# Last attention: minima of two units made independent, and VectorE copying one turned unit in six

### What is the reference?

```python
scale = 1.0 / np.sqrt(hd).astype(np.float32)
q = jnp.transpose(q * scale, (0, 2, 1, 3))
...
q = _fq_sym(q, axis=-1)
k = _fq_sym(k, axis=-1)
v = _fq_sym(v, axis=2)
attn = jnp.einsum('bhqd,bhkd->bhqk', q, k)
attn = jax.nn.softmax(attn.astype(jnp.float32), axis=-1)
attn = _fq_unsigned(attn, axis=-1)
...
x = x + _L3_xattn_ref(_layernorm(x, axis=-1), ctx_2048, L3_xattn_Wq, L3_xattn_bq, L3_xattn_Wkv, L3_xattn_bkv, L3_xattn_Wp, L3_xattn_bp)
```

### What does the change do?

In `attend3` each unit now has its own reduction: the scores are multiplied by the negative step, and the result is a minimum that starts from a constant. GpSimd's step takes the smaller of the two minima and adds the constant; the exponential negates its input. The wait of the second unit's reduction for the first one's is gone. `DR` goes from 16 to 6, so that VectorE copies units 5, 11, 17 and so on. `qkv3` writes the negative steps only. In `gqa` VectorE makes the rotation tables after its first statistics, not ahead of them. In `xatt2` GpSimd's residual (`keep`) of a tile is made one iteration later than before, ahead of the next tile's `rstd`, and after the tile's normalisation.

```diff
@@ -873,14 +873,15 @@
         def _(dve):
             half = GD // 2
             cos, sin = w("cos"), w("sin")
-            for m, name in enumerate(("qn", "kn")):
-                wn = w(name)
-                nc.vector.tensor_tensor(rot[:, 2 * m, 0:half], cos, wn[:, 0:half], ALU.mult)
-                nc.vector.tensor_tensor(rot[:, 2 * m, half:], cos, wn[:, half:], ALU.mult)
-                nc.vector.scalar_tensor_tensor(rot[:, 2 * m + 1, 0:half], sin, -1.0, wn[:, half:], ALU.mult, ALU.mult)
-                last = nc.vector.tensor_tensor(rot[:, 2 * m + 1, half:], sin, wn[:, 0:half], ALU.mult)
-            last.then_inc(s["tables"], 1)
-            dve.wait_ge(s["tables"], 1)
+
+            def tables():
+                for m, name in enumerate(("qn", "kn")):
+                    wn = w(name)
+                    nc.vector.tensor_tensor(rot[:, 2 * m, 0:half], cos, wn[:, 0:half], ALU.mult)
+                    nc.vector.tensor_tensor(rot[:, 2 * m, half:], cos, wn[:, half:], ALU.mult)
+                    nc.vector.scalar_tensor_tensor(rot[:, 2 * m + 1, 0:half], sin, -1.0, wn[:, half:], ALU.mult, ALU.mult)
+                    last = nc.vector.tensor_tensor(rot[:, 2 * m + 1, half:], sin, wn[:, 0:half], ALU.mult)
+                last.then_inc(s["tables"], 1)
 
             def stats(t):
                 j = t % 2
@@ -910,6 +911,8 @@
 
             def rope(t):
                 j = t % 2
+                if t == 0:
+                    dve.wait_ge(s["tables"], 1)
                 dve.wait_ge(s["k_copied"], t + 1)
                 dve.wait_ge(s["q_copied"], t * 4 + 4)
                 nc.vector.tensor_reduce(nq[:, j, 0], rb[:], X, ALU.add).then_inc(s["summed"], 1)
@@ -959,6 +962,8 @@
                 at(norm, i + 3)
                 at(sums, i)
                 at(scale, i + 3)
+                if i == -2:
+                    tables()
                 at(rope, i + 2)
                 at(stats, i + 4)
 
@@ -1690,6 +1695,7 @@
                 nc.gpsimd.tensor_tensor(sm[:, t % 2, 1:2], sm[:, t % 2, 0:1], k["neg_half"][:], ALU.pow).then_inc(s["rstd"], 1)
 
             def keep(t):
+                pool.wait_ge(s["normed"], t + 1)
                 x_ready(pool, t)
                 if t >= XB:
                     pool.wait_ge(s["y"], t - XB + 1)
@@ -1708,8 +1714,8 @@
             for i in range(-6, B):
                 at(rms, i + 2)
                 at(squares, i + 3)
+                at(keep, i + 5)
                 at(rstd, i + 6)
-                at(keep, i + 6)
                 if i == -5:
                     clear_spent(nc, k)
 
@@ -2286,7 +2292,7 @@
         s = semaphores(nc, k, "qkv3_", """
             padded weights_next x_loaded0 x_loaded1 x_loaded2 x_loaded3 c_loaded0 c_loaded1 c_loaded2 c_loaded3
             e_loaded0 e_loaded1 e_loaded2 e_loaded3 q_stored0 q_stored1 stats mean var rstd normed xT_psum xT qk_psum qk amax step_max recip
-            divided rounded q_step n_step q_placed kq k_hi k_r1 k_mid k_r2 k_lo v_psum v v_part v_range v_all v_scale v_recip v_divided v_done
+            divided rounded n_step q_placed kq k_hi k_r1 k_mid k_r2 k_lo v_psum v v_part v_range v_all v_scale v_recip v_divided v_done
             qT_psum qT kT_psum kT""")
         QP = k["psum"][:, 0:4, :].rearrange("p (j b) c -> p j (b c)", j=2)
         QB = QP.bitcast(BF16).rearrange("p j (h m) -> p j h m", h=NH)
@@ -2475,8 +2481,7 @@
                 nc.vector.tensor_scalar(step[:, NH:], amax[:, NH:], 1.0 / 127.0, 1e-8, ALU.mult, ALU.max).then_inc(s["step_max"], 1)
                 dve.wait_ge(s["step_max"], t + 1)
                 nc.vector.reciprocal(inv, step).then_inc(s["recip"], 1)
-                nc.vector.tensor_scalar(steps[:, 0, t], step[:, 0:NH], HD ** -0.5, None, ALU.mult).then_inc(s["q_step"], 1)
-                nc.vector.tensor_scalar(steps[:, 1, t], step[:, 0:NH], HD ** -0.5, -1.0, ALU.mult, ALU.mult).then_inc(s["n_step"], 1)
+                nc.vector.tensor_scalar(steps[:, t], step[:, 0:NH], HD ** -0.5, -1.0, ALU.mult, ALU.mult).then_inc(s["n_step"], 1)
                 dve.wait_ge(s["recip"], t + 1)
                 nc.vector.tensor_tensor(qk[:, j], qk[:, j], inv.unsqueeze(2).to_broadcast([P, 2 * NH, HD]), ALU.mult).then_inc(s["divided"], 1)
                 dve.wait_ge(s["divided"], t + 1)
@@ -2597,12 +2602,13 @@
 
 
 
+
     W3 = 3 * 32
     UK = B * P // 2
     UC = UK // P
     UN = 2 * NH
     NU = B * UN
-    KR, TR, DR = 8, 3, 16
+    KR, TR, DR = 8, 3, 6
     LN255 = 5.541263545158426
     with ExitStack() as ctx:
         def sb(name, shape, dt=F32):
@@ -2668,7 +2674,7 @@
             def bias(n):
                 t, h = n // NH, n % NH
                 pool.wait_ge(s["kept"], 2 * n + 2)
-                nc.gpsimd.tensor_scalar(mx[:, t % 2, h, 2:3], mx[:, t % 2, h, 1:2], -1.0, LN255, ALU.mult, ALU.add).then_inc(s["bias"], 1)
+                nc.gpsimd.tensor_scalar(mx[:, t % 2, h, 2:3], mx[:, t % 2, h, 0:1], mx[:, t % 2, h, 1:2], LN255, ALU.min, ALU.add).then_inc(s["bias"], 1)
 
             for n in range(NU // 2):
                 bias(n)
@@ -2682,7 +2688,7 @@
                 act.wait_ge(s["bias"], n + 1)
                 if n >= 2:
                     act.wait_ge(s["turned"], u - 2)
-                nc.scalar.activation(ex[:, u % 4:u % 4 + 2], kept[:, u % KR:u % KR + 2], ACT.Exp, bias=mx[:, t % 2, h, 2:3],
+                nc.scalar.activation(ex[:, u % 4:u % 4 + 2], kept[:, u % KR:u % KR + 2], ACT.Exp, bias=mx[:, t % 2, h, 2:3], scale=-1.0,
                                      accum_out=sums[:, t % 2, h:h + 1]).then_inc(s["exped"], 2)
 
             def evacuate(u):
@@ -2704,12 +2710,10 @@
                 t, h, half = u // UN, u % UN // 2, u % 2
                 best = mx[:, t % 2, h]
                 dve.wait_ge(s["scores"], u + 1)
-                if half:
-                    dve.wait_ge(s["kept"], u)
                 if u >= KR:
                     dve.wait_ge(s["exped"], u - KR + 1)
-                nc.vector.tensor_tensor_reduce(kept[:, u % KR], S[:, u % 2], zero[:].to_broadcast([P, UK]), steps[:, 0, t, h:h + 1], best[:, 0:1] if half else -3.0e38,
-                                               ALU.add, ALU.max, best[:, half:half + 1]).then_inc(s["kept"], 1)
+                nc.vector.tensor_tensor_reduce(kept[:, u % KR], S[:, u % 2], zero[:].to_broadcast([P, UK]), steps[:, t, h:h + 1], 3.0e38,
+                                               ALU.add, ALU.min, best[:, half:half + 1]).then_inc(s["kept"], 1)
 
             def evacuate(u):
                 dve.wait_ge(s["turned"], u + 1)
@@ -3329,7 +3333,7 @@
             KT = kept.enter_context(nc.sbuf_tensor("keys_turned", [96, B, NH // 2, P], BF16))
             V = kept.enter_context(nc.sbuf_tensor("values", [P, B, D], F16))
             v_step = kept.enter_context(nc.sbuf_tensor("values_step", [P, D], F32))
-            steps = kept.enter_context(nc.sbuf_tensor("queries_step", [P, 2, B, NH], F32))
+            steps = kept.enter_context(nc.sbuf_tensor("queries_step", [P, B, NH], F32))
             q_rows = kept.enter_context(nc.sbuf_tensor("queries_rows", [96, 2, NH * P // 2], F32))
             q_ahead = kept.enter_context(nc.sbuf_tensor("queries_ahead", [96, 2, NH * P], BF16))
             qkv3(nc, k, res[0], ctx_T, qT, steps, KT, V, v_step, arena[0], nothing, hand(6, 8, 10), q_rows, q_ahead)
```

### What did one profiled run look like?

How to read it: one execution, slowest core, us unless ns; L and a number is a source line. 1 busy time by engine, 2 the same in 40 slices (tenths; PEclk the granted TensorE clock), 3 DMA queues, 4 the chain that set the end, 5 groups by cost and what they waited for, 6 DMA issues and landing times. The chain is left out here.

```text
span 2771.3 us, 52221 instructions
## 1 busy us (share of the span) xinstructions
PE 2384.0 (86%) x19970; PEld 1670.0 (60%) x19970; DVE 1848.9 (67%) x4516; ACT 1650.5 (60%) x3007; POOL 581.3 (21%) x658
## 2 busy tenths in 40 slices
PE   6978999998999978689798768888888888799999
PEld 4745676676566644467466645666665666566666
DVE  6847767764434279676575778999999999733321
ACT  4545657665333257444343459999999999722222
POOL 2214343331222123322232040000000000012111
PEclk9989999999999999899999999999999999999999
DMA  3120000000200020210101331000000000000000
GB/s 144 44 85 8 9 8 20 6 7 5 94 27 12 22 97 31 77 36 23 44 29 36 96 94 73 9 17 9 17 9 25 9 17 10 24 8 23 20 4 12
DMA packets 58951, 92.91 MB, mean 34 GB/s; under 512 B 5441, under 2 KB 54609, under 8 KB 57681
## 3 DMA queue, kind: packets, MB, share of 16 engines
q1 hardware_dynamic: 58704, 89.57, 9.6%
HBM read 66.48 MB, written 23.07 MB: 32 GB/s over the span
## 5 line engine op out<-in xcount | busy, mean ns | idle before, releaser
L2685 ACT ACTIVATE attend_ex<-arena,attend_mx 128x2048 uint16<-128x2048 f32 x256 | 535.3, 2091 | 1.6 <-PE psum L2776 1.0
L2776 PE MATMUL psum<-ident_b,attend_ex 128*128 128x128 bf16 x4096 | 316.9, 220 | 128.5 <-ACT attend_ex L2685 123.9
L2711 DVE CUSTOM_DVE_ANT_0 arena<-psum,attend_zero,attend_mx 128x1024 f32<-128x1024 f32 x256 | 343.7, 1342 | 57.4 <-PE psum L2767 43.8
L1510 PE MATMUL psum<-arena,moe_tokT 128*128 128x512 f32 (+2 forms) x896 | 361.6, 548 | 3.1 <-DVE moe_h L1397 3.0
L2711 DVE CUSTOM_DVE_ANT_0 arena<-psum,attend_zero,queries_step 128x1024 f32<-128x1024 f32 x256 | 327.5, 1279 | 6.3 <-PE psum L2767 6.3
L2776 PEld LDWEIGHTS psum<-ident_b,attend_ex 128*128 128x128 bf16 x4096 | 234.0, 98 | 152.4 <-ACT attend_ex L2685 151.2
L2767 PE MATMUL psum<-keys_turned,queries_ahead 96*128 96x512 bf16 x1024 | 310.0, 384 | 4.0 <-DVE attend_mx L2711 2.0
L2690 ACT COPY attend_pw<-psum 128x512 f32<-128x512 f32 x480 | 278.0, 667 | 1.0 <-PE psum L2776 1.0
L2786 PEld LDWEIGHTS psum<-values,attend_pw 128*128 128x128 f16 x4096 | 176.0, 96 | 141.9 <-issue 24.5
L1510 PEld LDWEIGHTS psum<-arena,moe_tokT 128*128 128x128 f32 x896 | 166.3, 192 | 139.3 <-issue 120.9
L1397 DVE TENSOR_TENSOR moe_h<-moe_sg,psum 128x512 f32<-128x512 f32 (+1 forms) x112 | 69.9, 625 | 266.3 <-PE psum L1510 259.4
(11 more groups left out here) (453 smaller groups left out, 4660.8 us busy)
## 6 DMA issues: line engine op xcount, KB each, us to landing
residual<-stored_rows SPq DMA_DIRECT2D x48, 128.0 KB, 1.7
queries_turned<-queries_rows SPq DMA_DIRECT2D x16, 384.0 KB, 3.1
queries_ahead<-queries_turned SPq DMA_DIRECT2D x16, 384.0 KB, 3.3
arena<-in_moe SPq DMA_DIRECT2D x1, 5704.0 KB, 18.2
arena<-in_gqa SPq DMA_DIRECT2D x1, 5440.0 KB, 17.6
arena<-in_moe SPq DMA_DIRECT2D x1, 4360.0 KB, 13.9
xatt_ct<-in_ctx_T SPq DMA_DIRECT2D x32, 128.0 KB, 2.3
residual<-stored_rows SPq DMA_DIRECT2D x16, 256.0 KB, 2.1
```

Source lines behind the costliest of these rows:

```text
L1510: last = nc.tensor.matmul(bank[:, q % 2, 0:size], tokT[:, i % 2, j, ic], wt[:, ic, at:at + size], start=ic == 0, stop=ic == DC - 1)
L2685: nc.scalar.activation(ex[:, u % 4:u % 4 + 2], kept[:, u % KR:u % KR + 2], ACT.Exp, bias=mx[:, t % 2, h, 2:3], accum_out=sums[:, t % 2, h: ...
L2711: nc.vector.tensor_tensor_reduce(kept[:, u % KR], S[:, u % 2], zero[:].to_broadcast([P, UK]), steps[:, 0, t, h:h + 1], best[:, 0:1] if hal ...
L2776: last = nc.tensor.transpose(TP[:, u % TR, c], counts[u % 4][:, c * P:(c + 1) * P], k["ident_b"][:])
```

### What were the times without the change?

| | before |
|---|---|
| time, median of 3 | 2766.62 us (2766.49 to 2766.64) |
| the profiled execution's own time; its span | 2773.17 us; 2771.3 us |
| busy in the span: PE, DVE, ACT, POOL | 2384.0, 1848.9, 1650.5, 581.3 us |
| first and last exponential of `attend3` start | 1662.9 us, 2404.4 us |
| busy from 1670 to 2400 us: PE, DVE, ACT, POOL | 590.8, 673.5, 728.0, 49.5 us |
| granted TensorE clock from 1670 to 2400 us | 1.00 of full speed |

### What did the forecast say?

ScalarE was taken to bound the last attention. 25.4 us for copies taken off it, less 2 for lost overlap, plus 1 for tables and constant, made about 24 us less: 2742 us, between 2736 and 2758.

### Did it help?

Change in run time: -1.1%.

The changed kernel takes 2736.43 us (2729.91 to 2737.54) against 2766.63. The ratio is 0.9885, 95% interval 0.9868 to 0.9902: by it 31.8 us less (27.1 to 36.5), 2734.8 us.

What follows compares the result with a forecast made beforehand.

Steps and rivals of the forecast that it cites:

- ScalarE's relief in the last attention: Last attention: 53 copies move from ScalarE to VectorE at 0.48 us each, 25.4 us less, all on the path.
- the 2 us set aside for lost overlap: Last attention: 2 us taken off the gain because VectorE might come level with ScalarE.
- the moved residual in the third block: `xatt2`, GpSimd's residual made later: no gain that could be priced, so nothing in the sum.
- VectorE would be level with ScalarE in the worse case: Last attention: VectorE needs 2.65 to 2.79 us a head without the small row scaling, ScalarE 2.78.
- GpSimd's join: Last attention: GpSimd's joining of the two minima costs what its step cost before.
- The way to slower: Last attention: 1.42 us spacing stays, VectorE needs about 2.95 us a head, 11 us more, near 2777; slower has 0.04.
- The tables and the dropped constant: Tables moved in the grouped attention and constant not written in the projection: perhaps 1 us less.

### Why was the prediction wrong?

The direction was right and the attention was right; the total was too small. The forecast was 2742 us, between 2736 and 2758; the ratio puts the kernel at 2734.8, 31.8 us under before instead of 24.

**The main cause is ScalarE's relief in the last attention, and its size was foreseen.** The prediction moved 53 copies from ScalarE to VectorE, at 0.48 us each, 25.4 us. The first and last exponential stand 716.3 us apart instead of 741.5, 25.2 less, and with the attention's part alone the kernel took 24.4 us less (20.5 to 28.5). By the traces the 2 us set aside for lost overlap weren't lost.

**The step that failed: "the moved residual in the third block, nothing that I can price", counted as zero.** It was worth 6.3 us in the trace of its stage `xatt2` (195.3 to 189.0; 195.2 to 197.3 in all the kernels that left it as before), and the kernel with this part alone took 10.5 us less (7.2 to 13.8; what the time shows beyond the trace stays open). The row that priced it stood in the trace before: VectorE's two-column multiply-add on the mean squares took 0.72 us, against 0.15 us for the one-column step just ahead of it. It started 0.04 us after GpSimd's 0.73 us residual and ended 0.03 us after it; on the last three tiles, where no residual runs, it took 0.17. With the residual elsewhere it took 0.17 us throughout, a settled iteration 10.84 us instead of 11.38, and the ten iterations from the third tile to the thirteenth 107.8 us instead of 113.2, 5.4 of the 6.3 us. Putting the residual in a third place, without the added wait, gave the same iteration of 10.84 us and 8.0 us less time (4.7 to 11.4), so it is the overlap and not the new order or the wait. The delay counted because the row maxima stand behind that step on VectorE, and TensorE's wait for them at one line fell from 8.2 to 2.6 us.

The Trainium skill says as much in "SBUF — State Buffer", section "Practical consequences": a VectorE `tensor_scalar` that runs in a mode using both ports, and any GpSimd instruction, exclude each other, and whoever issues second blocks for the whole of the first. The trace agrees, with 0.72 us against 0.17; that the one-column step kept its 0.15 us in the changed kernel, where it ran inside the residual, fits its remark that the operands must meet that mode's conditions.

**VectorE would be level with ScalarE in the worse case, 2.65 to 2.79 us a head.** It came out just under the low end: independent reductions follow each other after 1.21 us, a copy costs 0.60, so a head costs 2.62 us without the scaling of finished rows, and ScalarE's 2.78 stays the bound. VectorE still waited 33.8 us for scores. GpSimd's join, taken to cost what its step cost before, took 295 ns instead of 197, and the exponentials waited 1.5 us for it in all.

**The way to slower: the 1.42 us from the start of a head's first reduction to that of its second stay, for 11 us more.** They didn't stay (1.21 us): they held the second half's wait for the first. And the case was overpriced. With one copy in six but the maxima left dependent the attention took 736.8 us, 4.7 less than before, not 11 more, because each copy stands between a first half and its second, in the very gap of that wait, and lengthened the pair by 0.39 us instead of 0.60: three heads took 8.44 us on VectorE, 2.81 a head instead of 2.95. With independent minima but the copies as before it took 738.8 us. So the two need each other: alone they give 4.7 and 2.7 us in the traces, together 25.

The Trainium skill's "VectorE: DVE Perf Modes", section "The DRAIN you can't avoid", reports that eight `tensor_copy` took as long with a semaphore after each as with one after the last, so that it costs nothing extra there. Here a wait for the reduction's result cost 0.21 us (1.42 against 1.21 to the next start): for this reduction, which writes out an accumulator, that does not hold.

**The tables and the dropped constant, "perhaps 1 us".** With the tables moved alone the time was the same (ratio 1.0001, 0.9993 to 1.001). The dropped constant (the projection no longer writes the positive steps) was not tried by itself.

### What carries over to other kernels?

Ahead of a change of order, look for short instructions of VectorE that take several times what their like takes elsewhere, and see what GpSimd runs at that moment: the excess is what moving either is worth, if VectorE's next step is waited for (here 0.55 us of excess became 0.54 us an iteration). When the bounding engine hands work to a second, price the second with its dependent waits, and put the new work into those waits: here the same copies were worth 5 us or 25, depending on whether the reductions waited for each other.

### What did the runs show of the hardware?

- A VectorE `tensor_scalar` of 128x2 f32 in SBUF started during a GpSimd 128x256 `tensor_tensor` ended only 0.03 us after it (0.72 us, where without that overlap it takes 0.17); a 128x1 `tensor_scalar` (0.15 us) and a `tensor_reduce` of 512 columns to 2 (0.68 us) under GpSimd's work kept their times.
- A reduction to an accumulator whose successor waits for its result delayed that successor by 0.21 us; a copy between the two took 0.60 us of the engine and lengthened the pair by only 0.39.
- Stages with unchanged code differ by 2.8 and 2.9 us between two executions: `mask_bit` took 177.2 us at a mean granted clock of 0.92 and 180.1 at 0.89, `arrow` 179.2 at 0.94 and 176.4 at 0.96 (1.00 being 2.4 GHz).
